# Six shared tiles behind the last expert, and another order of the final sums

**Trace summary.** One profiled execution on the slowest core, in us unless ns is written; L12 is line 12 of the kernel. 1 busy time (PEld: TensorE's weight loads), 2 busy tenths in 40 slices (PEclk: granted clock), 3 DMA queues, 4 the chain that ended last, 5 costly groups with the idle time before them and its releaser, 6 DMA issues.

```text
span 401.1 us, 6483 instructions
## 1 busy us (share of the span) xinstructions
PE 353.6 (88%) x1870; PEld 279.8 (70%) x1870; DVE 195.0 (49%) x700; ACT 137.3 (34%) x409; POOL 264.3 (66%) x305
## 2 busy tenths in 40 slices
PE   0889999999999878999999989988989899999940
PEld 0878989898896654777777667666757666777730
DVE  3698889879979650233333223222323222333224
ACT  4425254153163831333233323232323232323210
POOL 8668655594671207477777777687787687887452
PEclk9999999999999885999999999999999999999995
DMA  8999996001001104598999999989999996555668
GB/s 279 401 356 380 267 270 194 0 2 65 2 2 65 50 20 115 150 273 241 287 260 273 231 258 241 264 201 267 230 266 242 258 250 145 88 92 64 179 199 290
DMA packets 45505, 77.40 MB, mean 193 GB/s; under 512 B 4928, under 2 KB 27968, under 8 KB 45344
## 3 DMA queue, kind: packets, MB, share of 16 engines
q1 hardware_dynamic: 33184, 58.12, 46.1%
q0 software_dynamic: 12288, 18.88, 24.6%
HBM read 59.25 MB, written 17.73 MB: 192 GB/s over the span
## 4 chain that ended last, share of the span: by engine, by line
PE 35%; DMA 25%; DVE 15%; issue 10%; POOL 10%; ACT 3%; SPq 0%; POOLq 0%; DVEq 0%
DMA routed_sum<-prod,slot_token 17%; PE bank L1072 10%; POOL routed_sum L426 7%; DMA qT<-token_rows,slot_token 6%; PE bank L1109 6%; PE bank L971 5%; POOL qT L416 3%; DVE prod L475 2%; DVE prod L478 2%; PE bank L1027 2%; DVE prod L599 2%; PE bank L1119 2%; PE bank L1091 2%; PE bank L956 2%; DMA kT<-routed_sum 1%
## 5 line engine op out<-in xcount | busy, mean ns | idle before, releaser
L426 POOL DMA_INDIRECT routed_sum<-prod,slot_token x64 | 101.4, 1585 | 41.6 <-DVE prod L624 16.0
L1072 PE MATMUL bank<-w_sb,xn 128*128 128x352 f32 x256 | 89.3, 471 | 1.3 <-ACT xn L860 0.7
L416 POOL DMA_INDIRECT qT<-token_rows,slot_token x64 | 67.9, 1061 | 28.7 <-issue 15.2
L613 DVE TENSOR_TENSOR he<-ge,bank 128x176 f32<-128x176 f32 x93 | 31.2, 338 | 106.9 <-ACT ge L843 83.7
L843 ACT ACTIVATE ge<-bank 128x176 f32<-128x176 f32 x93 | 29.5, 317 | 145.2 <-PE bank L1072 145.2
L1109 PE MATMUL bank<-wb_sb,prod 96*128 96x256 f32 x256 | 65.9, 379 | 0.0
L1072 PEld LDWEIGHTS bank<-w_sb,xn 128*128 128x128 f32 x256 | 49.5, 195 | 20.0 <-issue 2.2
L624 DVE TENSOR_SCALAR prod<-bank,qT 128x256 f32<-128x256 f32 x64 | 31.0, 484 | 45.2 <-PE bank L1109 38.7
L362 POOL TENSOR_TENSOR kv<-kT 128x256 f32<-128x256 f32 x64 | 39.0, 610 | 20.4 <-PE bank L958 20.0
L1109 PEld LDWEIGHTS bank<-wb_sb,prod 96*128 96x128 f32 x256 | 43.5, 190 | 3.5
L1072 PE MATMUL bank<-sw_sb,kT 128*128 128x352 f32 x128 | 42.0, 469 | 0.0
(11 more groups left out here) (117 smaller groups left out, 509.4 us busy)
## 6 DMA issues: line engine op xcount, KB each, us to landing
w_sb<-in_wa SPq DMA_DIRECT2D x64, 352.0 KB, 5.0
wb_sb<-in_wb SPq DMA_DIRECT2D x64, 192.0 KB, 5.3
routed_sum<-blank SPq DMA_DIRECT2D x2, 2176.0 KB, 23.5
token_rows<-rows SPq DMA_DIRECT2D x16, 160.0 KB, 1.9
kT<-in_ctx SPq DMA_DIRECT2D x1, 2304.0 KB, 17.7
T<-in_taps SPq DMA_DIRECT2D x4, 512.0 KB, 7.5
T<-routed_sum SPq DMA_DIRECT2D x4, 512.0 KB, 5.8
X<-in_x SPq DMA_DIRECT2D x1, 1536.0 KB, 12.8
```

The costliest lines, as they stand in the source:

```text
L416: pool.indirect_dma_start(out=xe[:, s, :], out_offset=None, in_=xf_dram, in_offset=bass.IndirectOffsetOnAxis(ap=slot_token[:, e:e + 1], ax ...
L426: pool.indirect_dma_start(out=acc_dram[i], out_offset=bass.IndirectOffsetOnAxis(ap=slot_token[:, e:e + 1], axis=0), in_=ye[:, e % YE_R, :] ...
L613: dve.tensor_tensor(he[:, u % 2, 0:FI], ge[:, u % 2, :], HH[u % 2][:, FI:2 * FI], ALU.mult).then_inc(he_ready, 1)
L1072: last = pe.matmul(HH[u % 2][:, 0:2 * FI], lhsT=xeT[:, e % 2, k, :] if routed else xfT(tile, k), rhs=w_sb[:, e % WR, k * 2 * FI:(k + 1) * ...
```

**Old kernel.**

| what | value |
|---|---|
| time, median of 3 | 398.11 us |
| time of the profiled execution | 402.99 us |
| its span | 401.1 us |
| TensorE busy | 353.6 us (88%) |
| GpSimd busy | 264.3 us (66%) |
| VectorE busy | 195.0 us (49%) |
| ScalarE busy | 137.3 us (34%) |
| GpSimd scatters (L426), 64 | 101.4 us busy, 41.6 us idle before them |
| GpSimd gathers (L416), 64 | 67.9 us busy, 28.7 us idle before them |
| chain that ended last, largest link | DMA of the scatters, 17% |

**Reference program.**

```python
x = x + xattn(ctx, ctx, layernorm(x), ssm_kernel, D)     # x: 16 x 128 x 256
xf = layernorm(x).reshape(2048, 256)
scores = softmax(xf @ gate_w.T)                          # 64 experts
gate, idx = top_k(scores, 6)
h  = silu(einsum('ecd,eid->eci', xe, w1)) * einsum('ecd,eid->eci', xe, w3)   # at most 128 rows each
ye = einsum('eci,edi->ecd', h, w2)
routed = sum over a token's 6 experts of gate * ye
z  = silu(xf @ sw1.T) * (xf @ sw3.T) @ sw2.T             # shared expert, every token
x  = x + routed + z
```

**Patch.** The number of shared tiles behind the last expert goes from four to six, so eight stand between the experts. The last expert's scatter goes to sum 1 and no longer to sum 0. A0 is loaded first, as soon as its 32 scatters have landed, and its groups 2 and 3 after the products up of the second of the six tiles, as group 2 of `kT` holds the transposed rows of tiles 8 to 11. GpSimd adds `X` to A0 for three groups. VectorE finishes the last tile first, then makes the whole sums of all four groups.

```diff
--- before.py
+++ after.py
@@ -51,8 +51,8 @@
 
 F_FIRST = 4
 F_TANH = 3
-F_LAST = 4
-OUT_ORDER = (0, 2, 1, 3)
+F_LAST = 6
+OUT_ORDER = (0, 1, 2, 3)
 
 
 def work_order():
@@ -214,7 +214,6 @@
         wb_in = [sem(f"wb_in{i}") for i in range(BLK)]
         xe_in = [sem(f"xe_in{i}") for i in range(XR)]
         added = [sem(f"added{i}") for i in range(2)]
-        last_add = sem("last_add_issued")
         a_in = [[sem(f"routed_in{i}_{g}") for g in range(GROUPS)] for i in range(2)]
         s_out = sem("out_done")
 
@@ -241,7 +240,7 @@
         half_sum, whole_sum = [[sem(f"{n}{g}") for g in range(GROUPS)] for n in ("half_sum", "whole_sum")]
 
         def sum_of(e):
-            return 0 if e == E - 1 else e % 2
+            return e % 2
 
         def adds_before(e, i):
             return sum(sum_of(d) == i for d in range(e))
@@ -300,11 +299,11 @@
                 sp.wait_ge(down_done, AT[e - WR] + 1)
                 load_weights(e)
 
-            for i, A, adds in ((1, A1, E // 2 - 1), (0, A0, E // 2 + 1)):
-                sp.wait_ge(added[i], 16 * adds)
+            for i, A in ((0, A0), (1, A1)):
+                sp.wait_ge(added[i], 16 * (E // 2))
                 for g in range(GROUPS):
-                    if i == 1 and g == GROUPS // 2:
-                        sp.wait_ge(last_add, 1)
+                    if i == 0 and g == GROUPS - 2:
+                        sp.wait_ge(up_done, UPS[len(ITEMS) - GB - 1][-1] + 1)
                     sp.dma_start(A(g), acc_dram[i][g * GB * P:(g + 1) * GB * P, :].rearrange("(t p) d -> p t d", p=P)
                                  ).then_inc(a_in[i][g], 16)
             for g in OUT_ORDER:
@@ -440,14 +439,12 @@
                 add_rows(e)
                 if e + XR < E:
                     fetch(e + XR)
-            pool.sem_inc(last_add, 1)
             pool.wait_ge(ye_ready, len(ITEMS) - F_LAST)
             for g in range(GROUPS - 1):
-                pool.wait_ge(a_in[1][g], 16)
-                pool.tensor_tensor(A1(g), A1(g), X[:, g * GB:(g + 1) * GB, :], ALU.add).then_inc(half_sum[g], 1)
-            pool.wait_ge(a_in[0][1], 16)
-            pool.wait_ge(half_sum[1], 1)
-            pool.tensor_tensor(A0(1), A0(1), A1(1), ALU.add).then_inc(whole_sum[1], 1)
+                pool.wait_ge(a_in[0][g], 16)
+                if g == GROUPS - 2:
+                    pool.wait_ge(ye_ready, len(ITEMS) - GB)
+                pool.tensor_tensor(A0(g), A0(g), X[:, g * GB:(g + 1) * GB, :], ALU.add).then_inc(half_sum[g], 1)
 
         @block.vector
         def _(dve):
@@ -738,18 +735,18 @@
                     finish(i - 1)
 
             def whole(g):
-                dve.wait_ge(a_in[0][g], 16)
+                dve.wait_ge(a_in[1][g], 16)
                 dve.wait_ge(half_sum[g], 1)
                 dve.tensor_tensor(A0(g), A0(g), A1(g), ALU.add).then_inc(whole_sum[g], 1)
 
+            finish(len(ITEMS) - 1)
             whole(0)
-            finish(len(ITEMS) - 1)
-            whole(2)
             dve.wait_ge(ye_ready, len(ITEMS))
-            dve.wait_ge(a_in[1][GROUPS - 1], 16)
-            dve.tensor_tensor(A1(GROUPS - 1), A1(GROUPS - 1), X[:, B - GB:B, :], ALU.add
+            dve.wait_ge(a_in[0][GROUPS - 1], 16)
+            dve.tensor_tensor(A0(GROUPS - 1), A0(GROUPS - 1), X[:, B - GB:B, :], ALU.add
                               ).then_inc(half_sum[GROUPS - 1], 1)
-            whole(GROUPS - 1)
+            for g in range(1, GROUPS):
+                whole(g)
 
         @block.scalar
         def _(act):
```

**Estimate beforehand.** The prediction took TensorE, just slower than GpSimd, to bound the expert stream. The end behind TensorE shrinks from 15.4 to 10.9 us, saving 4.5 us; 1.6 us of added waits leave 2.9 us net: 395.2 us, between 393.0 and 397.8.

**Outcome.** New time over old: 1.0128, so slower.

The changed kernel takes 404.79 us (median of three runs, 404.12 to 405.02) against 398.11 us: slower by 6.7 us by the medians. The ratio on record is 1.0128 with a 95% interval of 1.0066 to 1.019, which is 5.1 us. On another chip, beside the experiments, it took 404.96 us against 399.1 us for the kernel before, ratio 1.0133 (1.0082 to 1.0185). The ratios are the estimates on record, made from the faster executions alone, and the medians stand for all of them, so a ratio is not the quotient of the two medians beside it.

The account below looks back on a forecast made before the run.

Parts of the forecast that it names:

- TensorE is just the slower engine of the stream: Expert stream before the change: TensorE at 3.35 us per expert with tiles, GpSimd at 3.26 us, TensorE waiting 8.6 us in all.
- its 3.24: Expert stream after the change: TensorE's predicted pace per expert in us with eight tiles, no slower than GpSimd's 3.26.
- GpSimd has idle time earlier in the stream that it can give up: Expert stream: GpSimd could use idle time to supply the last expert's rows, wanted 8 us sooner; 1.6 us of waits added.
- Added waits of 1.6 us: Expert stream: TensorE waits 1.6 us more for gathers, cutting the 4.5 us gain to 2.9 us net.
- The last expert done about 8 us earlier: End of the stream: last expert done near 367 us, last scatter starting near 369 us and landing near 375 us.
- 10.9 us behind TensorE in place of 15.4: After TensorE's last matmul: last tile 0.5 us, five VectorE adds of 1.23 us, gaps, store 4.0 us; 4.5 us less.
- The strongest way to a slower kernel: Denser stream leaves GpSimd's chain in place or delays it, TensorE waits 6 us more, end near 399.6 us; slower: 0.12.

**Why the prediction was wrong.**

The forecast was 395.2 us, faster by 2.9 us; measured were 404.79 us against 398.11, slower by 6.7 us.

**The main cause.** The expert stream is held by GpSimd's chain of scatters and gathers, and not by TensorE. GpSimd takes 3.26 us an expert to issue them, and 3.45 us before the change (193.4 us over 56) with its waits for earlier scatters to land, on DMA engines that are 94 to 101% busy; TensorE needs 3.13 us by itself. Taking two shared tiles out of the stream shortens only TensorE's part, which turns into waits for gathered rows, and the tiles are then paid in full behind the last expert. The stretch from the first expert's scaled rows to the 57th's, with what TensorE needs for it by itself (56 experts at 2.49 us and 9 or 7 tiles at 4.0 us), shows it:

| kernel | stretch | TensorE's own need |
|---|---|---|
| before | 186.9 us | 175.4 us |
| the new sums alone, four tiles | 185.3 us | 175.4 us |
| the two tiles moved alone | 185.8 us | 167.4 us |
| after, two traces | 187.6 and 184.5 us | 167.4 us |
| before, 14 gathers taken off GpSimd, same bytes | 184.8 us | 175.4 us |
| after, 14 gathers taken off GpSimd, same bytes | 185.0 us | 167.4 us |
| before, a third of each later expert's weight bytes left out | 176.8 us | 175.4 us |
| after, the same bytes left out | 176.4 us | 167.4 us |
| after, these bytes left out and 14 gathers taken off GpSimd | 171.4 us | 167.4 us |

Eight microseconds less of TensorE work change nothing (186.9 and 185.3 us against 185.8, 187.6 and 184.5), and taking 14 gathers off GpSimd changes little (184.8 and 185.0 us); fewer bytes bring about 10 us, and relieving GpSimd on top of that 5 us more. With the fewer bytes alone the changed kernel's scatters followed one another every 3.29 us, next to GpSimd's own 3.26, with hardly a wait for a landing left. So TensorE's last matmul, at 385.7 and 382.4 us in the two four-tile traces, ends at 390.9, 392.7 and 390.8 us in the six-tile ones: on average 7.4 us later, close to the 8.0 us of two tiles. With the two tiles moved alone and the sums left as they were, the kernel took 402.8 us against 401.0: slower by 2.6 us by the ratio of 1.0066.

The load on the DMA engines is what makes the landings slow enough to hold GpSimd. Besides the run with fewer bytes, the last stretch of the stream shows it: from 330 us on, with all weights loaded and the DMA engines about 60% busy, GpSimd kept its 3.26 us in the traces before and after with no such wait until its gathers ended. Late weights are ruled out: in every trace they lay ready at least 23 us before TensorE used them. Open is how much the two sums add, as a scatter has to wait for the one before last: no run used a third sum.

**Step by step.**

- *TensorE is just the slower engine of the stream, at 2.7 us an expert and 3.35 us with its share of tiles, against GpSimd's 3.26.* This is the step that failed first. Undisturbed experts follow one another every 2.49 us (transposes of their rows at 165.41, 167.89 and 170.38 us), and shared tiles every 4.0 us (products up at 377.77, 381.77 and 385.76 us after), so ten tiles among 61 experts make 3.15 us. The 3.35 us are close to the pace at which the stream ran with TensorE's waits in it (186.9 us over 56 experts, 3.34 us), so waits were probably counted as need. TensorE was already the faster one before the change, and the stream had nothing to win by work taken off it. (By the prediction's own sum the pace after the change would be 3.22 us and not its 3.24.)
- *GpSimd has idle time earlier in the stream that it can give up.* Failed. Beyond its fixed gap of 0.3 us it idled 10.7 us in the stream before and 11.5 after. The profile names VectorE for the largest part of it, but once the stream was under way the scaled rows lay ready 5 to 11 us ahead of nearly every scatter. The only other thing that a scatter waits for is the landing of the scatter before it on the same sum. In the trace after, 14 of the 15 scatters of the stream that GpSimd idled over 0.5 us for started 0.78 or 0.79 us after that landing, so it was the releaser. The scatters take 5 to 6 us from issue to landing while the DMA engines are 94 to 101% busy. This idle time was no reserve, and GpSimd's pace was 3.26 us only where it had none.
- *The DMA engines were left out.* A busy share of about nine tenths stood in the page from 170 to 330 us, and no term of the sum used it. The Trainium skill says in DMA: Bandwidth & Descriptors, under Issuing engines are not separate DMA queues, that transfers of all issuing engines end up on the same 16 DMA engines and interleave there. The runs agree: 14 gathers moved from GpSimd to SyncE at the same bytes brought 2.1 us in the stretch of the kernel before, and in that of the changed kernel 2.6 us against one of its traces and nothing against the other.
- *Added waits of 1.6 us, TensorE done near 387 us.* Mis-sized by its cause: the waits grew by 6.4 us in this pair of traces (9.4 to 15.8 us), and TensorE was done at 392.7 us.
- *The last expert done about 8 us earlier, the last scatter near 369 us.* Failed with the stream: the last expert's rows were scaled at 373.8 us in place of 374.9, the last scatter started at 374.6 in place of 378.0.
- *10.9 us behind TensorE in place of 15.4.* Right in size, 10.3 us. But it was credited to the new sums, and most comes with the six tiles: moving the tiles alone leaves 8.3 us. The new order adds 2.0 us to that, as all four whole sums and one half sum, five adds of 1.2 us, stand behind the last tile, where the old order has three and makes the others ahead of it or on GpSimd.
- *The strongest way to a slower kernel: GpSimd's chain stays where it was, TensorE gains 6 us of waits.* That is what happened to the stream, 0.7 us apart and 6.4 us of waits. Its 399.6 us were too low by 5.2 us. It was set up on a trace in which the kernel before ran 4.9 us longer than its median.

What stays open: the traces of a kernel scatter by 2 to 3 us in the stream, so the 5 to 7 us of the whole are accounted for only in part by size. Two moved tiles with the shorter end (+2.6 us by the runs) and the five adds (+2.0 us by the spans) make 4.6 us; the rest is within the intervals of these runs.

**What to carry to other kernels.**

Before work is moved out of a stage, compute what each engine needs for that stage by itself, its waits for the landing of its own transfers included, and compare it with how long the stage takes: only taking work off the one that fills the stage shortens it. Where TensorE has waits in a stage and moved work cannot fill waits in its new place, moving it out costs its full price. When a wait is put down to an engine, look up when that engine was really done; here it had been done for 5 to 11 us, and the true releaser was a transfer.

**What the runs showed of the hardware.**

The DMA engines were 94 to 101% busy at only 240 to 270 GB/s in this mix of weight rows, gathers and adding scatters, while the profile before shows up to 401 GB/s for the large loads at the start. The busy share told that they were loaded, the rate did not. The Trainium skill gives about 358 GB/s as a core's share of HBM in DMA: Bandwidth & Descriptors, under Specifications; by that figure alone, as an estimate, this stream would have had a quarter or more of its rate to spare. The measurements differ from it on both sides: the loads at the start ran above it, and in the stream, well below it, a third of the weight bytes left out still brought 9 to 11 us. How much more the engines could have moved there is not shown, as TensorE's pace set when weights were issued.

With a third of the weight bytes of each later expert left out of the changed kernel, the median time from issue to landing of a gather fell from 5.2 to 4.3 us, and that of a scatter from 5.6 to 4.7 us (170 to 330 us of the traces).

In the changed kernel TensorE's granted clock fell once in the middle of the stream, to half (1.2 GHz) from 249.5 to 252.9 us, right behind a gather wait of 2.25 us; an expert's four matmuls up then took 2.33 us in place of 1.35. The timeline of TensorE:

```profile
248.83 0.44 PE L1116 MATMUL bank<-ident,qT 128*128 128x128 f32 x2 [2.25 <-DMA qT<-token_rows,slot_token]
...
249.32 1.78 PE L1106 MATMUL bank<-wb_sb,prod 96*128 96x256 f32 x4
250.90 2.33 PE L1069 MATMUL bank<-w_sb,xn 128*128 128x352 f32 x4
253.06 0.38 PE L1116 MATMUL bank<-ident,qT 128*128 128x128 f32 x2
...
254.36 1.35 PE L1069 MATMUL bank<-w_sb,xn 128*128 128x352 f32 x4
```

Four other six-tile traces show such a dip too, in the second trace of the changed kernel behind a wait of 1.78 us, and no trace with four tiles does, though a wait of 3.66 us in one of those, the kernel before with 14 gathers taken off GpSimd, passed without one. As other engines hold the stream, the dip probably cost little; no run took it away alone.
